# Cross-attention and a ternary feed-forward layer: transposing the second norm's output by DMA instead of TensorE

## The edit

Each tile's two fp16 halves (128 x 1024) are transposed by one DMA on SP's queue, straight from `x2_parts` to `x2T`. SP issues it when GpSimd has written the low half and the DMA of the tile before has landed. The transposes on TensorE, the PSUM bank, ScalarE's copies and the fp16 identity are gone. ScalarE, before it writes the next tile's high half, now waits for the DMA. The stores of the output, on the same queue, are issued between the transposes.

```diff
+            def turn_x2(t, at, parts):
+                sp.wait_ge(x2l_ready, t + 1)
+                wait(sp, x_turned, t * 16)
+                sp.dma_start_transpose(row(x2T, at).rearrange("p (c r) -> p c r", r=P),
+                                       parts.rearrange("p a d -> p (a d)")).then_inc(x_turned, 16)
-            with sp.Fori(0, TILES) as t:
+            def store(t):
                 sp.wait_ge(out_ready, t + 1)
                 sp.dma_start(batch(out, t), row(X1, t)).then_inc(out_done, 16)
+            for t in range(TPB):
+                turn_x2(t, t, x2_parts_early[t % 2][:, :, :])
+            for u in range(TPB):
+                turn_x2(TPB + u, TPB + u, x2_parts[:, :, :])
+                if u > 0:
+                    store(u - 1)
+            store(TPB - 1)
+            for b in range(1, BLOCKS - 1):
+                for j in range(TPB):
+                    sp.wait_ge(up_done, b * HC)
+                    turn_x2((b + 1) * TPB + j, (b + 1) % 2 * TPB + j, x2_parts[:, :, :])
+                for u in range(TPB):
+                    store(b * TPB + u)
+            for u in range(TPB):
+                store(LAST - TPB + 1 + u)
...
             def x2_high(t, rows, parts, buffers=1):
                 act.wait_ge(x2_ready, t + 1)
-                wait(act, xt_done, t + 1 - buffers)
+                wait(act, x_turned, t * 16 + 16 * (1 - buffers))
                 nc.scalar.activation(parts[:, 0, :], rows[:, :], ACT.Copy).then_inc(x2h_ready, 1)
-            def xt_out(t, at):
-                act.wait_ge(xt_done, t + 1)
-                nc.scalar.activation(row(x2T, at), x_bank[:, :], ACT.Copy).then_inc(xt_ready, 1)
...
-            def transpose_x2(t, parts):
-                pe.wait_ge(x2l_ready, t + 1)
-                wait(pe, xt_ready, t)
-                for part in range(2):
-                    for k in range(KD):
-                        at = (part * KD + k) * P
-                        last = nc.tensor.transpose(x_bank[:, at:at + P], parts[:, part, k * P:(k + 1) * P],
-                                                   ident16[:, :])
-                last.then_inc(xt_done, 1)
...
                 with pe.Fori(0, NJ) as j:
-                    pe.wait_ge(xt_ready, b * TPB + TPB)
+                    pe.wait_ge(x_turned, b * (16 * TPB) + 16 * TPB)
```

More of the change, by code:

```diff
@@ L88, in xattn_ffn @@
         ident = sb("ident", [P, P], F32)
-        ident16 = sb("ident16", [P, P], F16)
         identb = sb("identb", [P, P], BF16)
@@ L129, in xattn_ffn @@
         w_bank = psum("w_bank", [P, 2 * D], BF16)
-        x_bank = psum("x_bank", [P, 2 * D], F16)
         attn_out, vt_bank = acc
@@ L148, in xattn_ffn @@
         s_stats2, var2_ready, rstd2_ready, x2_ready = sem("s_stats2"), sem("var2_ready"), sem("rstd2_ready"), sem("x2_ready")
-        x2h_ready, x2l_ready, xt_done, xt_ready = sem("x2h_ready"), sem("x2l_ready"), sem("xt_done"), sem("xt_ready")
+        x2h_ready, x2l_ready, x_turned = sem("x2h_ready"), sem("x2l_ready"), sem("x_turned")
         gate_done, up_done, silu_ready, h_ready = sem("gate_done"), sem("up_done"), sem("silu_ready"), sem("h_ready")
@@ L385, in slot @@
                     x2_high(t, x2_early[t % 2], x2_parts_early[t % 2], buffers=2)
-                if isinstance(b, int) and b == LAST:
-                    xt_out(TPB - 2, TPB - 2)
                 if not isinstance(b, int) or b >= 1:
@@ L395, in slot @@
                     wt_out(b - 2)
-                if ln2_slot(b - 2) and b < LAST:
-                    xt_out(b - 2 - LN2_AT, b - 2 - LN2_AT)
                 spread_scales(b)
@@ L406, in _, with ffn_block @@
                 slot(b, b % 2, b // 2)
-            xt_out(TPB - 1, TPB - 1)
             wt_out(LAST - 1)
-            def ffn_block(b, at_next):
+            def ffn_block(b):
                 first = isinstance(b, int) and b == 0
@@ L439, in chunks @@
                             x2_high((b + 1) * TPB + j, normed[0], x2_parts)
-                        if cc == 3 and not first and not last:
-                            xt_out((b + 1) * TPB + j, at_next * TPB + j)
                 if first:
@@ L449, in ffn_block @@
                         x2_high(TPB + u, normed[0], x2_parts)
-                        xt_out(TPB + u, at_next * TPB + u)
                 else:
@@ L462, in _ @@
             nc.scalar.activation(silu_table[:, :], ones[:, :], ACT.Silu)
-            ffn_block(0, 1)
+            ffn_block(0)
             with act.Fori(1, BLOCKS - 1) as b:
-                ffn_block(b, b - 1)
-            ffn_block(BLOCKS - 1, 0)
+                ffn_block(b)
+            ffn_block(BLOCKS - 1)
         @block.vector
@@ L579, in _ @@
             dve.wait_ge(ident_made, 2)
-            nc.vector.tensor_copy(ident16[:, :], ident[:, :]).then_inc(idents_cast, 1)
             nc.vector.tensor_copy(identb[:, :], ident[:, :]).then_inc(idents_cast, 1)
@@ L795, in slot @@
                 qk(b, p)
-                if ln2_slot(b - 2):
-                    transpose_x2(b - 2 - LN2_AT, x2_parts_early[(b - 2 - LN2_AT) % 2])
                 if not isinstance(b, int) or b >= 2:
@@ L813, in _ @@
             qk_first()
-            pe.wait_ge(idents_cast, 2)
+            pe.wait_ge(idents_cast, 1)
             for b in range(1, 4):
@@ L821, in _ @@
                 slot(b, b % 2, b // 2)
-            transpose_x2(TPB - 1, x2_parts_early[(TPB - 1) % 2])
             attend(LAST, 1)
@@ L828, in ffn_block @@
                 first = isinstance(b, int) and b == 0
-                last_block = isinstance(b, int) and b == BLOCKS - 1
                 with pe.Fori(0, NJ) as j:
-                    pe.wait_ge(xt_ready, b * TPB + TPB)
+                    pe.wait_ge(x_turned, b * (16 * TPB) + 16 * TPB)
                     for cc in range(PER_J):
@@ L848, in ffn_block @@
                             transpose_w(j * 2 + (GU_STEPS - 1 + cc // 2), 1 - cc // 2)
-                        if cc == PER_J - 1 and not first and not last_block:
-                            transpose_x2((b + 1) * TPB + j, x2_parts)
                 if first:
@@ L865, in ffn_block @@
                                                     start=(c == 0 and part == 0), stop=(c == HC - 1 and part == 1))
[L867 to L870, removed]
                     last.then_inc(proj_done, 1)
@@ L879, in ffn_block @@
                         ss.then_inc(ss_done, 1)
-                    if first and u in (1, 2):
-                        transpose_x2(TPB + u, x2_parts)
             pe.wait_ge(wt_ready, GU_STEPS - 2)
```

## The program it belongs to

```python
def xattn(Q, K, V):                                  # per batch: (128, 512) each
    score = sigmoid(einsum('bdn,bdm->bnm', Q, K) / sqrt(128))
    return einsum('bvn,bnm->bvm', V, score)
def ffn(x, w_gate_up, w_proj):                       # (4096, 512), (512, 2048)
    gate, up = split(einsum('bsd,hd->bsh', x, ternary_quant(w_gate_up)), 2, axis=-1)
    h = silu(gate) * up
    return einsum('bsh,dh->bsd', rms_norm(h), ternary_quant(w_proj))
x = x + xattn(layernorm(x), ctx, ctx)                # x, ctx: (16, 128, 512) fp32
x = x + ffn(layernorm(x), w_gate_up, w_proj)
```

## Where the time went without the edit

| What | Value |
|---|---|
| time, median of 3 runs | 514.05 us (513.53 to 514.06) |
| span of the profiled execution | 512.2 us |
| TensorE busy | 479.9 us (94%) |
| VectorE busy | 331.1 us (65%) |
| GpSimd busy | 242.0 us (47%) |
| ScalarE busy | 233.8 us (46%) |
| SP's DMA queue | 6,912 packets, 12.59 MB, 7.7% of 16 engines |

### Profiler output for the unedited kernel

How to read it: one execution, slowest core, us unless ns; L and a number is a source line. 1 busy time by engine, 2 the same in 40 slices (tenths; PEclk the granted TensorE clock), 3 DMA queues, 4 the chain that set the end, 5 groups by cost and what they waited for, 6 DMA issues and landing times.

```text
span 512.2 us, 7864 instructions
## 1 busy us (share of the span) xinstructions
PE 479.9 (94%) x2282; PEld 284.4 (56%) x2282; DVE 331.1 (65%) x522; ACT 233.8 (46%) x332; POOL 242.0 (47%) x197
## 2 busy tenths in 40 slices
PE   6998898999898779899999999999999999999997
PEld 3564555555443334388544458854445884444685
DVE  5999999999889988942277871147776104555311
ACT  3978687789867467532244430024443002333100
POOL 5656565588336656742256652026556102544300
PEclk9999999999999999899999999999999999999999
DMA  7344444441212112001000000100000010000011
GB/s 186 98 96 94 102 82 104 84 96 27 41 23 41 20 20 41 0 14 45 25 0 0 0 0 22 41 20 0 0 0 0 20 41 22 0 0 0 0 42 41
DMA packets 12432, 19.08 MB, mean 37 GB/s; under 512 B 1152, under 2 KB 5248, under 8 KB 12416
## 3 DMA queue, kind: packets, MB, share of 16 engines
q0 software_dynamic: 5504, 6.29, 8.5%
q1 hardware_dynamic: 6912, 12.59, 7.7%
HBM read 20.97 MB, written 4.19 MB: 49 GB/s over the span
## 4 chain that ended last, share of the span: by engine, by line
PE 57%; DVE 20%; issue 14%; ACT 4%; DMA 2%; POOL 1%; DVEq 0%; ACTq 0%; SPq 0%; POOLq 0%
PE pair L843 32%; PE acc L864 23%; DVE w_q L527 4%; DVE w_q L522 4%; DVE w_q L531 3%; ACT half_b L351 2%; DVE w_q L539 2%; DMA X<-x 1%; DVE w_sum L502 1%; DVE X L496 1%; DVE w_q L535 1%; PE x_bank L789 1%; DVE h L678 1%; ACT scale_b L353 1%; DVE normed L491 1%
## 5 line engine op out<-in xcount | busy, mean ns | idle before, releaser
L843 PE MATMUL pair<-x2T,WT 128*128 128x512 f16 (+1 forms) x1024 | 227.0, 383 | 0.0
L843 PEld LDWEIGHTS pair<-x2T,WT 128*128 x1024 | 100.1, 99 | 119.7 <-issue 4.7
L295 POOL TENSOR_TENSOR sq_acc<-sq_acc,silu 128x512 f32<-128x512 f32 x64 | 99.7, 1558 | 127.8 <-ACT silu L437 127.8
L864 PE MATMUL acc<-WpT,h_hi 128*128 128x512 f32 x256 | 101.2, 395 | 0.0
L864 PE MATMUL acc<-WpT,h_lo 128*128 128x512 f32 x256 | 99.8, 390 | 0.0
L678 DVE TENSOR_TENSOR h<-silu,pair 128x512 f32<-128x512 f32 x64 | 43.9, 685 | 53.6 <-PE pair L843 48.0
L437 ACT ACTIVATE silu<-h 128x512 f32<-128x512 f32 x64 | 40.2, 628 | 83.7 <-DVE h L678 83.7
L422 ACT ACTIVATE silu<-pair 128x512 f32<-128x512 f32 x64 | 37.8, 591 | 76.4 <-PE pair L843 76.4
L779 PE MATMUL acc<-scores,VT 128*128 128x512 f32 x128 | 58.6, 601 | 8.8 <-DVE X L496 8.8
L721 DVE SCALAR_TENSOR_TENSOR X<-acc,inv_rms,X 128x512 f32<-128x512 f32 (+1 forms) x16 | 12.0, 750 | 71.8 <-PE acc L864 66.8
L864 PEld LDWEIGHTS acc<-WpT,h_hi 128*128 128x128 f32 x256 | 48.1, 188 | 10.0
(11 more groups left out here) (75 smaller groups left out, 549.8 us busy)
## 6 DMA issues: line engine op xcount, KB each, us to landing
X<-x SPq DMA_DIRECT2D x16, 256.0 KB, 2.9
C<-ctx SPq DMA_DIRECT2D x16, 256.0 KB, 2.6
w_in<-w_gate_up POOLq DMA_DIRECT2D x16, 256.0 KB, 3.9
out<-X SPq DMA_DIRECT2D x16, 256.0 KB, 2.0
w_in<-w_proj POOLq DMA_DIRECT2D x8, 256.0 KB, 4.0
```

The lines of the kernel that those rows point to most:

```text
L295: nc.gpsimd.tensor_tensor(sq_acc[:, :], sq_acc[:, :], silu[cc % 2][:, :], ALU.add).then_inc(acc_ready, 1)
L843: last = nc.tensor.matmul(pair[p][:, side, :], w[:, k * P:(k + 1) * P], rows, start=(k == 0 and part == 0), stop=(k == KD - 1 and part == 1))
L864: last = nc.tensor.matmul(acc[u % 2][:, :], rows[:, c, u * P:(u + 1) * P], WpT[:, c, :], start=(c == 0 and part == 0), stop=(c == HC - 1 a ...
```

## A guess before measuring

The prediction took TensorE as the bound, the chain of waits being almost pure TensorE from 249 us on. It summed 514.05 - 3.6 + 0.5 = 511, predicting 511.0 us, range 508.2 to 524.0.

## Timing with the edit

Change in run time: -1.0%.

The changed kernel took 508.35 us (median of 4 runs, 506.17 to 509.66) against 513.79 us before, a ratio of 0.9895 (95% interval 0.9868 to 0.9922). A second set of runs gave 508.63 against 514.23 us. The profiled execution has a span of 504.1 us; it is the fastest of the four.

What follows compares the result with a forecast made beforehand.

Steps and rivals of the forecast that it cites:

- Tiles 8 to 15, turned inside gate/up loops, give 8 x 0.45 = 3.6 us: Gate/up loops: with some ten microseconds to spare between tiles, removing TensorE's transposes of these tiles wins 3.6 us.
- The first four tiles give nothing, as their DMA hides behind VectorE's weight work: Attention stage and its end: VectorE's weight quantisation sets the pace, a DMA up to about 6.5 us hides, nothing won.
- Tiles 4 to 7 go through one buffer: First block's projection: four DMAs of T and three rewrites of about 2 us; the last lands at about 232 + 4T.
- T, from the issue of one such DMA to its landing, is 4.5 us: Transposing DMAs of tiles 4 to 7: 4.5 us each, so second block's gate/up starts half a microsecond to one later.
- the forecast's sum of 511.0 us: Whole kernel: 514.05 us, less 3.6 for tiles 8 to 15, plus 0.5 for the late serial chain of tiles 4 to 7.
- side case of a T under 3.8 us: Tiles 4 to 7: with each DMA under 3.8 us, all twelve transposes would be won, kernel at 508.6 us.
- Four transposes in the projection cost 1.8 us: First block's projection: without TensorE's transposes of tiles 4 to 7, second block's gate/up could start at 247.4 instead of 249.25.
- The way to end slower, 524 us with T = 7.8 us: Tiles 4 to 7: DMA needs 5.8 plus 2.0 us; serial chain ends at 263, 14 us late; kernel about 524 us.

## Looking back

### Why the prediction was right in sign and 2.7 us too high

**The main cause.** The kernel became 5.4 us faster because TensorE, which sets the end from the first block's projection on, no longer spends time on the transposes of tiles 4 to 15, 0.45 us for each tile. With TensorE's transposes of those tiles put back as dead work, into a bank that nobody reads, while the DMA still fed the matmuls, the kernel took 513.64 us, against 514.23 before the change and 508.63 after it: 5.0 of the 5.6 us came back. The chain of waits shows where. From the start of the first block's projection to the second block's gate/up loop it took 30.48 us before, 28.25 after (29.87 in a second profile, with 1.62 us of slower clock) and 30.48 with the dead work; from there to the last matmul 259.51, 255.79 (both profiles) and 259.52 us. With ScalarE's copies of the same tiles put back instead, 12 of 1.04 us, the kernel took 508.76 us: they cost nothing that the runs show.

- *Tiles 8 to 15, turned inside gate/up loops, give 8 x 0.45 = 3.6 us.* Right. From the second block's gate/up loop to the last matmul the chain of waits is 3.72 us shorter.
- *The first four tiles give nothing, as their DMA hides behind VectorE's weight work.* The last one's DMA is issued at 131.25 us and lands 2.7 us later; the first gate/up matmul starts at 137.60 us, so 3.6 us were to spare. That nothing was won there was not measured by itself: the start of the projection varied from 216.84 to 220.10 us among five profiles of kernels that all turned these tiles by DMA, too widely to tell. TensorE's dead transposes of tiles 4 to 15 alone brought the time back to 0.9983 of before (0.9965 to 1.0002), which leaves little for the rest.
- *Tiles 4 to 7 go through one buffer, so that four DMAs of T each come one after another, with a rewrite of the buffer of about 2 us between them.* The mechanism was right: ScalarE's writes wait for the DMA, and the transposes are issued 5.04 us apart, 3.0 for the DMA and 2.0 for the rewrite.
- *T, from the issue of one such DMA to its landing, is 4.5 us.* This is the step that failed, a term that was too large: the DMA takes 3.0 us. The 4.5 us lay between the 2.0 us of a plain store and 5.8 us, which is 91 ns for each of 1,024 pieces, the mean of a queue whose packets were 1.8 KB (12.59 MB over 6,912). The transposes added 1,056 small packets a tile at 20 ns each, 1.3 us over 16 engines. So the last DMA lands 2.9 us before the matmuls that read it, instead of half a microsecond to a microsecond too late for the old start of the gate/up loop. The 1.8 us that TensorE's four transposes had taken in the projection were won, where the forecast's sum of 511.0 us gave them up. What came about was its side case of a T under 3.8 us, put at 508.6: 508.35 us. A page of the Trainium skill bears on this term: Advanced Engine Details and Errata, in X-Bar Transpose (TRN2), says that transposing DMAs on this chip are as fast as regular ones. The trace agrees nearly: 3.0 us against 2.0 for a store and 2.6 to 2.9 for the input loads of the same size.
- *Four transposes in the projection cost 1.8 us.* A little more. From the projection's start to the second block's gate/up loop the chain of waits is 2.23 us shorter. Of these, 4 x 0.46 are the transposes, and the other 0.38 lie in the matmuls themselves, 27.84 us in six pieces before and 27.46 in two after.
- *The way to end slower, 524 us with T = 7.8 us.* The condition did not hold, but the way exists. With each of these four tiles transposed twice by DMA, 6.1 us and more instead of 3.0, the kernel took 520.43 us: TensorE waited 10.6 us, and a clock of 0.50 after the wait cost another 2.0 us, a term that the forecast did not have.

The profile overstates the gain. Its span fell by 8.1 us, the time by 5.4. 1.93 us of the difference lie ahead of the projection. A second profile of the same kernel began the projection 0.9 us later; it also had a clock of 0.57 between 218 and 222 us, and the projection's first 24 matmuls took 1.6 us longer.

### What to carry to other kernels

When work moves from the engine that sets the end to a DMA, add up two things: the engine's own time for it, which was won here as the data landed in time, and the chain through the buffers that the DMA now holds longer, whose end must lie ahead of the reader. Here the margin was 2.9 us for four transposes in turn, and three more microseconds for each of them made the kernel 11.8 us slower. Price a DMA by a transfer of the same bytes rather than by packet times of another size: here the mean time of 1.8 KB packets overstated small ones more than four times.

### What the runs showed of the hardware

- A transposing DMA of 128 x 1024 fp16, SBUF to SBUF, landed in 3.0 us in the second stage and in 2.7 us for the first four tiles. Its instruction occupied SP's queue for 1.23 us, where a plain store took 0.34 us, and 0.57 right behind a transpose. The Trainium skill, in VectorE: DVE Perf Modes, The three transpose paths, gives 1309 ns for one 128 x 128 bf16 square by DMA. Eight times that figure would be an estimate of 10.5 us; eight fp16 squares in one DMA took 3.0 us here.
- TensorE's eight transposes of a tile took 0.45 us in the gate/up loops. In the projection, where fp32 matmuls stand before and after them, they took 0.46 us, and with the 0.38 us that the matmuls were longer for four tiles they cost 0.56 us a tile.
- The granted clock was 0.50 (1.2 of 2.4 GHz) after an idle time of 10.6 us, and once 0.57 in the mean of 4 us after a stretch in which TensorE was busy 3.72 of 6 us. The gate/up loop behind the first took 2.0 us longer, the 24 matmuls in the second 1.6 us.
